# First groups of pairs issued between the last tables, in three banks each

### What does this kernel compute?

```python
norm = feat / max(norm2(feat), 1e-12)                 # 32 x 32 pixels, 256 channels
A = einsum("nc,cc,cm->nm", norm, W, norm.T)           # likeness of every pixel to every pixel
top = argmax(A.reshape(n, 32, 32), axis=-1)           # best pixel in each of 32 rows
x = local_feat[row, top]                              # (n, 32 rows, c)
y = depthwise_conv1d(x, conv_w, 7 taps, valid) + conv_b   # 26 positions
y = (y - mean(y)) / sqrt(var(y) + 1e-5) * gamma + beta
y = where(y >= 0, y, 0.01 * y)                        # then the mean over the 26 positions
out = mean(y)                                         # per pixel, added to the residual
```

### What was edited?

Groups 0 to 3 (pairs 0 to 7) are put behind tables 17, 19, 21 and 23 in the order of TensorE and ScalarE, and one table later in that of VectorE; in GpSimd's order they stay behind all tables. From table 16 on the tables rotate over banks 3, 4 and 7 and the early pairs over banks 0, 1 and 2. The second tile's near stages move to tables 18, 20, 22 and 24. GpSimd's products take the first eight places of the ring once, and then share four.

```diff
@@ -46,6 +46,9 @@
 
 TOK_BANK, SMALL_BANK = 4, 7
 Y_BANKS, NEAR_BANK = 5, 5
+EARLY_GROUPS = {17: 0, 19: 1, 21: 2, 23: 3}
+EARLY_PAIRS = 2 * len(EARLY_GROUPS)
+MIXING = min(EARLY_GROUPS) - 1
 
 ALL_PAIRS = TILES * PAIRS
 GROUPS = ALL_PAIRS // 2
@@ -58,10 +61,29 @@
 NEAR_STAGES = {"sim0": 0, "sim1": 1, "turn": 3, "count": 4}
 NEAR_BEFORE = 9
 
-NEAR_FIRST = {7: (0, "sim0"), 9: (0, "sim1"), 11: (0, "turn"), 13: (0, "count"), 19: (1, "sim0"), 22: (1, "sim1")}
-NEAR_SECOND = {0: "turn", 2: "count"}
+NEAR_FIRST = {7: (0, "sim0"), 9: (0, "sim1"), 11: (0, "turn"), 13: (0, "count"), 18: (1, "sim0"), 20: (1, "sim1"), 22: (1, "turn"), 24: (1, "count")}
 KEYS_AFTER = [3, 4, 5, 6]
 LOWER_FROM = [5, 8]
+
+
+def pair_bank(g):
+
+    return g % 3 if g < EARLY_PAIRS else (g - EARLY_PAIRS - 2) % Y_BANKS
+
+
+def table_bank(n):
+
+    return TABLE_BANKS[n % 4] if n < MIXING else [3, 4, 7][n % 3]
+
+
+def g_place(n):
+
+    return n if n < EARLY_PAIRS else EARLY_PAIRS + n % 4
+
+
+def last_before(place, n):
+
+    return max((m for m in range(n) if place(m) == place(n)), default=None)
 
 
 def near_start(tile):
@@ -112,7 +134,7 @@
     return steps, after
 
 
-def conv_order():
+def conv_order(lag):
 
     items = []
 
@@ -120,12 +142,15 @@
         items.append(("table", n))
         if n in KEYS_AFTER:
             items.append(("keys", KEYS_AFTER.index(n)))
+        if lag and n - lag in EARLY_GROUPS:
+            items.append(("group", EARLY_GROUPS[n - lag]))
         if n in NEAR_FIRST:
             items.append(("near", *NEAR_FIRST[n]))
-    for p in range(GROUPS + SUM_LAG + 2):
+        if not lag and n in EARLY_GROUPS:
+            items.append(("group", EARLY_GROUPS[n]))
+    done = sum(n + lag < F_TABLES for n in EARLY_GROUPS)
+    for p in range(done, GROUPS + SUM_LAG + 2):
         items.append(("group", p))
-        if p in NEAR_SECOND:
-            items.append(("near", 1, NEAR_SECOND[p]))
         for tile in range(2, TILES):
             items.extend(("near", tile, stage) for stage, n in NEAR_STAGES.items() if p == near_start(tile) + n)
     return items
@@ -370,15 +394,12 @@
         def load_block(k):
             return x_pix[:, k, :], d["x"][:, k * STRIDE:(k + 1) * STRIDE, :]
 
-        def pair_bank(g):
-            return g % Y_BANKS
-
         def sum_of(tile):
 
             return ps[:, NEAR_BANK if tile == TILES - 1 else SMALL_BANK, tile % 2 * C:(tile % 2 + 1) * C]
 
         N_CONSTS = 3
-        order = conv_order()
+        order, vector_order, pool_order = [conv_order(lag) for lag in (0, 1, F_TABLES)]
         pool_steps, added_after = additions()
 
         def wait_slot(eng, q):
@@ -790,19 +811,20 @@
             def table(n):
 
                 i, q = divmod(n, 4)
-                bank = ps[:, TABLE_BANKS[n % 4], :]
-                if n >= 4:
-
-                    if summed_on_pe(n - 4):
-                        pe.wait_ge(S["f_lo_ready"], n - 3)
+                bank = ps[:, table_bank(n), :]
+                before = last_before(table_bank, n)
+                if before is not None:
+
+                    if summed_on_pe(before):
+                        pe.wait_ge(S["f_lo_ready"], before + 1)
                     else:
-                        pe.wait_ge(S["g_summed"], on_vector(n - 4))
+                        pe.wait_ge(S["g_summed"], on_vector(before))
                 rng = slice(q * TERMS, (q + 1) * TERMS)
                 ins = mm(bank, of_tile(i, q), row_terms[rng, :], start=True, stop=not summed_on_pe(n))
                 if summed_on_pe(n):
 
                     pe.wait_ge(S["g_ready"], n + 1)
-                    ins = mm(bank, ident[:], g_ring[:, n % GR, :], start=False, stop=True)
+                    ins = mm(bank, ident[:], g_ring[:, g_place(n), :], start=False, stop=True)
                 ins.then_inc(S["table_ready"], 1)
 
             def keys(n):
@@ -849,11 +871,12 @@
                     pe.wait_ge(ot_mixed[u], (tile // 2 + 1) * 2 * 16)
                 if tile == 0:
                     pe.wait_ge(S["f_lo_ready"], 2 * a + 2)
-                if g in TABLE_BANKS:
-                    pe.wait_ge(S["f_lo_ready"], F_TABLES)
-                if g >= Y_BANKS:
-
-                    pe.wait_ge(S["z_even" if g % 2 else "z_odd"], (g - Y_BANKS) // 2 + 1)
+                before = last_before(pair_bank, g)
+                if before is not None:
+
+                    pe.wait_ge(S["z_odd" if before % 2 else "z_even"], before // 2 + 1)
+                elif pair_bank(g) in TABLE_BANKS:
+                    pe.wait_ge(S["f_lo_ready"], max(n for n in range(F_TABLES) if table_bank(n) == pair_bank(g)) + 1)
                 y = ps[:, pair_bank(g), :]
                 first = ot[:, u, a // 2 if a % 2 == 0 else a // 2 + 1, :]
                 second = ot[:, u, a // 2 + 1, :] if a % 2 == 0 else ot_mix[:, u, a // 2, :]
@@ -1189,7 +1212,7 @@
                 if tile is not None:
                     take_sum(tile)
 
-            for kind, *n in order:
+            for kind, *n in vector_order:
                 {"table": table, "keys": keys, "near": near, "group": group}[kind](*n)
 
         @block.scalar
@@ -1510,15 +1533,16 @@
                     pool.wait_ge(S["f_mixed_first"], 2 * 16)
                 if n == 11:
                     pool.wait_ge(S["f_mixed_rest"], 2 * 16)
-                if n >= GR:
-                    pool.wait_ge(S["f_lo_ready"], n - GR + 1)
+                before = last_before(g_place, n)
+                if before is not None:
+                    pool.wait_ge(S["f_lo_ready"], before + 1)
                 if a % 2 == 0:
                     src, pat = feat[:, a // 2 + ch, :], ch
                 elif ch == 0:
                     src, pat = feat[:, a // 2 + 1, :], 2
                 else:
                     src, pat = f_mixed[:, a // 2, :], 3
-                g = g_ring[:, n % GR, :].rearrange("p (o c) -> p o c", o=2)
+                g = g_ring[:, g_place(n), :].rearrange("p (o c) -> p o c", o=2)
                 G.tensor_tensor(g, w_taps[:, 2 * pat:2 * pat + 2, :], src.unsqueeze(1).broadcast_to([P, 2, C]), ALU.mult).then_inc(S["g_ready"], 1)
 
             def add(g):
@@ -1556,7 +1580,7 @@
                 if p == GROUPS + ADD_LAG:
                     finish(TILES - 2)
 
-            for kind, *n in order:
+            for kind, *n in pool_order:
                 if kind == "table":
                     table(*n)
                 elif kind == "group":
```

More of the change, by code:

```diff
@@ L295, in build @@
         g_ring = z_ring[:].rearrange("p s u n -> p (s u) n")
-        GR = 2 * ZR
         acc = sb("acc", [P, 2, 2 * C])
@@ L1125, in low @@
                 dve.wait_ge(S["f_hi_ready"], n + 1)
-                src = ps[:, TABLE_BANKS[n % 4], :] if summed_on_pe(n) else g_ring[:, n % GR, :]
+                src = ps[:, table_bank(n), :] if summed_on_pe(n) else g_ring[:, g_place(n), :]
                 V.tensor_tensor(f_lo[:, n // 2, n % 2, :], src, f_hi[:, n // 2, n % 2, :], ALU.subtract).then_inc(S["f_lo_ready"], 1)
@@ L1132, in table @@
                     dve.wait_ge(S["table_ready"], n + 1)
-                    g = g_ring[:, n % GR, :]
-                    V.tensor_tensor(g, g, ps[:, TABLE_BANKS[n % 4], :], ALU.add).then_inc(S["g_summed"], 1)
+                    g = g_ring[:, g_place(n), :]
+                    V.tensor_tensor(g, g, ps[:, table_bank(n), :], ALU.add).then_inc(S["g_summed"], 1)
                 for k in ([n - 1] if n else []) + ([n] if n == F_TABLES - 1 else []):
@@ L1350, in table @@
                     act.wait_ge(S["table_ready"], n + 1)
-                    src = ps[:, TABLE_BANKS[n % 4], :]
+                    src = ps[:, table_bank(n), :]
                 else:
                     act.wait_ge(S["g_summed"], on_vector(n))
-                    src = g_ring[:, n % GR, :]
+                    src = g_ring[:, g_place(n), :]
                 A(f_hi[:, n // 2, n % 2, :], src, ACT.Copy).then_inc(S["f_hi_ready"], 1)
```

### What does the profiler show before the change?

The page is one execution under the profiler, slowest core; times in us unless marked ns, Lnnn a source line. Parts: engine busy times, 40 slices in busy tenths (PEclk is TensorE's granted clock), DMA queues, the critical chain, the costliest instruction groups (busy, mean ns, idle before and its releaser), DMA issues.

```text
span 346.8 us, 7289 instructions; the slowest of 8 cores (345.7 to 346.8 us)
## 1 busy us (share of the span) xinstructions
PE 314.8 (91%) x2578; PEld 181.3 (52%) x2578; DVE 271.9 (78%) x628; ACT 263.2 (76%) x777; POOL 243.5 (70%) x266
## 2 busy tenths in 40 slices
PE   4998899999999989799999989998999999997864
PEld 3794566666666648694333434444444444353333
DVE  2687896978779655849999789797989888988774
ACT  1247796868668664068644699999999999999992
POOL 6351896658545475949999127878887878787985
PEclk9999999999999999789999999999999999999998
DMA  5451040522304012020000000001000010000000
GB/s 135 140 113 43 4 47 3 89 47 44 58 1 61 3 32 62 0 60 31 2 1 23 0 11 15 16 20 28 15 2 23 16 26 15 24 17 24 15 2 31
DMA packets 9577, 11.25 MB, mean 32 GB/s; under 512 B 1594, under 2 KB 7748, under 8 KB 9540
## 3 DMA queue, kind: packets, MB, share of 16 engines
q1 hardware_dynamic: 8448, 10.17, 13.5%
q10 hardware_dynamic: 1092, 0.61, 0.7%
HBM read 3.69 MB, written 1.06 MB: 14 GB/s over the span
## 4 chain that ended last, share of the span: by engine, by line
PE 46%; ACT 26%; DVE 18%; DMA 4%; issue 3%; POOL 2%; SPq 1%; DVEq 0%
ACT junk L1372 13%; ACT z_ring L1384 8%; PE ps L805 6%; PE ps L490 4%; PE ps L682 4%; PE ps L492 4%; PE ps L491 4%; DVE z_ring L1185 3%; PE ps L618 2%; PE ps L666 2%; PE ps L638 2%; PE ps L801 2%; DMA x_pix<-in_x 2%; PE ps L652 2%; DVE mx L999 2%
## 5 line engine op out<-in xcount | busy, mean ns | idle before, releaser
L1532 POOL TENSOR_TENSOR acc<-z_ring,acc 128x512 f32<-128x512 f32 x69 | 87.9, 1275 | 23.0 <-ACT z_ring L1384 16.6
L1185 DVE SCALAR_TENSOR_TENSOR z_ring<-ps,ssq,rows_bc 128x256 f32<-128x256 f32 x208 | 86.3, 478 | 1.8
L1372 ACT ACTIVATE junk<-ps 128x256 f16<-128x256 f32 x208 | 80.9, 462 | 1.0 <-PE ps L863 0.7
L1384 ACT ACTIVATE z_ring<-z_ring 128x1024 f32<-128x1024 f32 x51 | 58.6, 1155 | 0.0
L1372 ACT ACTIVATION_READ_ACCUMULATOR junk<-ps 128x1 f32 x208 | 57.1, 287 | 0.0
L1465 POOL TENSOR_TENSOR big<-big,rz 128x512 f32<-128x512 f32 (+1 forms) x25 | 25.7, 1026 | 33.0 <-DVE rz L1014 32.6
L860 PE MATMUL ps<-big,ot 128*128 128x512 f16 x104 | 39.5, 380 | 7.1 <-DVE z_ring L1185 7.1
L861 PE MATMUL ps<-big,ot 128*128 128x512 f16 x104 | 39.4, 379 | 0.0
L1268 ACT ACTIVATE big<-ps 64x512 f32<-64x512 f32 x49 | 28.8, 587 | 3.4 <-PE ps L652 3.1
L1522 POOL TENSOR_TENSOR z_ring<-w_taps,feat 128x512 f32<-128x512 f32 x20 | 27.1, 1377 | 5.1 <-ACT feat L1311 5.1
L999 DVE TENSOR_REDUCE mx<-ps 128x8 f32<-128x512 f32 (+1 forms) x25 | 16.8, 671 | 15.7 <-PE ps L618 15.7
(11 more groups left out here) (207 smaller groups left out, 795.5 us busy)
## 6 DMA issues: line engine op xcount, KB each, us to landing
z_ring<-z_ring SPq DMA_DIRECT2D x6, 256.0 KB, 4.1
ot_mix<-ot SPq DMA_DIRECT2D x16, 96.0 KB, 2.1
out<-out_sb SPq DMA_DIRECT2D x8, 128.0 KB, 2.1
feat<-in_w_qkv SPq DMA_DIRECT2D x1, 768.0 KB, 8.7
res_even<-z_ring SPq DMA_DIRECT2D x3, 256.0 KB, 4.0
w_taps<-taps_apart SPq DMA_DIRECT2D x12, 64.0 KB, 3.3
res_odd<-z_ring SPq DMA_DIRECT2D x3, 256.0 KB, 3.9
x_pix<-in_x SPq DMA_DIRECT2D x4, 128.0 KB, 5.4
```

Source lines behind the costliest of these rows:

```text
L1185: last = V.scalar_tensor_tensor(z_ring[:, slot, u, at], ps[:, pair_bank(2 * p + u), at], ssq[:, slot, 2, n:n + 1], rows_bc[:, 0, :], ALU.m ...
L1372: last = A(junk[:, g % 4 * 2 + o, :], ps[:, pair_bank(g), o * C:(o + 1) * C], ACT.Square, accum_out=ssq[:, g // 2 % ZR, 0, n:n + 1])
L1384: A(z, z, ACT.Prelu, alpha=NEG_SLOPE).then_inc(S["l_ready"], 1)
L1532: G.tensor_tensor(acc[:, u, :], *terms, ALU.add).then_inc(S["l_added"], 1)
```

### How long did it take before?

| | us |
|---|---|
| median of 3 runs | 348.24 (348.14 to 348.81) |
| profiled execution, its own time | 348.62 |
| its span on the slowest core | 346.8 |
| TensorE busy | 314.8 (91%) |
| VectorE busy | 271.9 (78%) |
| ScalarE busy | 263.2 (76%) |
| GpSimd busy | 243.5 (70%) |

### What was predicted before the run?

ScalarE's start of group 4 decides: 205.9 us before, 208.9 after (VectorE's chain to 207.8, pair 8 0.9, handovers 0.2). Those 3.0 us stay to the end, giving 351.2 us, range 347.8 to 353.2.

### What happened to the run time?

The kernel now needs 2.8% more time.

The kernel got slower: 358.53 us against 348.34 us before (six runs each), a ratio of 1.0282 with a 95% interval of 1.0261 to 1.0303. One of the six runs after was disturbed (520.65 us) and is not in the ratio, and the other five lie between 357.08 and 358.98 us, with a median of 358.33 us. The forecast was 351.2 us with a range to 353.2 us. The profiled execution took 358.74 us, with a span of 356.9 us on the slowest core.

The account below looks back on a forecast made before the run.

Parts of the forecast that it names:

- The wait at table 16: TensorE at table 16: no wait forecast for its bank, only perhaps 0.5 us lost near there to GpSimd's fewer places.
- the smaller ring: GpSimd's products near table 16: fewer places cost perhaps 0.5 us, included in the forecast; its later additions have slack.
- TensorE at full clock throughout: TensorE's work among the tables: priced with the clock at 1.00, such as 7 us of early pairs and 0.9 us for pair 8.
- Pair 8 waits for the low halves behind group 3 and the count: VectorE's chain from group 2's end (about 200.5) to table 24's low half (207.8), which frees pair 8 on TensorE.
- From group 4 on the order is the old one, so the delay stays: After the tables: ScalarE is nearly always busy from group 4, so its 3.0 us later start carries to the end.
- The strongest way to the other side: VectorE runs its 17 us without waits, group 4 starts near 204.9, kernel takes 347.2 us; chance of faster 0.20.
- the ten us of ScalarE's work that the change moves: Four groups moved among the tables, where ScalarE is busy 2 of 5 us, would take some 10 us off its later work.

### Why was the prediction wrong?

The direction was right, and the size was not: 351.2 us was forecast, with a range of 347.8 to 353.2 us, and 358.5 us was measured. Two steps failed: a wait of TensorE at table 16 that the forecast did not have, and TensorE's clock, which it took as full throughout.

**Main cause.** The change makes TensorE wait in two new places inside and behind the tables, and in or behind each wait its clock falls to half (0.50 granted; on six of eight cores at the first, on all eight at the second). About half of the loss is the waits and the longer chain, and half is the clock. From the first table to the last ramp over a whole group, the slowest core went from 180.0 to 191.0 us. With small matmuls that nobody reads put into the two gaps, so that the clock stayed full and the waits stayed as they were, it was 185.4 us, and the kernel took 354.0 instead of 358.5 us: 5.5 of the 11.0 us are the clock. Of the 5.4 us left at full clock, 4.8 us stand where ScalarE starts group 4, where the forecast had 3.0 us, 0.5 us come between groups 4 and 5, and 0.1 us behind.

**The wait at table 16: missed.** The forecast let TensorE reach table 16 with no more than 0.5 us lost to the smaller ring. But with three banks in rotation from table 16 on, that table takes bank 4, last held by table 14, while in the kernel before it took the bank of table 12. TensorE stood idle for 1.45 us until the low half of table 14 was written. With only the rotation changed, so that table 16 follows table 13, the gap was 0.17 us, group 0 came 1.2 us sooner than on the cores that had kept their clock, and the kernel took 354.9 us.

**TensorE at full clock throughout: missed.** The forecast priced all of TensorE's work by rows with the clock at 1.00. After the gap of 1.45 us it was 0.50 to 0.66 from 184 to 190 us on the slowest core. Two matmuls that add a table took 2.08 us instead of 1.12 us, and group 0 came 3.0 us later there (32.1 us after the first table) than on two of the eight cores that kept their clock (29.2 us). With the gap gone, no core fell there. At the second gap, of 4.1 us, all eight fell, and pairs 8 and 9 took 1.7 us each on the slowest core instead of 0.9 us. The Trainium skill, in TensorE: Matmul & The Clock Gate, section Part 1: The HAM clock gate, says that "the default state is throttled, and activity releases the throttle", with two states of 1.2 and 2.4 GHz. The trace agrees on the two states, as the granted clock is 0.50 or 1.00 but for the windows in which it changes. It agrees on activity too: the clock fell where TensorE was idle for 1.45 and 4.1 us, and matmuls that nobody reads in the same gaps were enough to keep it at 1.00.

**Pair 8 waits for the low halves behind group 3 and the count: right.** The forecast put 7.3 us between the end of group 2 on VectorE and the low half of table 24, as a chain through an addition, a high half, squares, ramp and root, a group and the count. On a core that kept its clock at table 16 it was 7.5 us (201.05 to 208.55 us). The chain began late, though: group 2 ended on VectorE 44.5 us after the first table, where the forecast had 42.9 us (200.5 less 157.6), and 1.2 of those 1.6 us are the wait at table 16. With VectorE told to write those low halves ahead of group 3 and the count, TensorE's gap shrank from 4.1 to 1.64 us and the kernel took 355.4 us. The forecast saw the wait, and not that a gap of that length on TensorE also slows what comes after it.

**"From group 4 on the order is the old one, so the delay stays": wrong in part.** The delay grew, but only up to group 5. From group 5 to the last ramp took 129.1 to 129.2 us before and 129.2 to 129.3 us after. From group 4 to group 5 took 2.6 us before, 3.6 to 4.4 us after, and 3.0 us with the fillers that kept the clock full, so the larger part is the half clock. The 0.5 us that are left fit a lead that was lost. Before, TensorE had finished the first pair of each of groups 1 to 4 some 0.7 to 1.9 us before ScalarE came to it. After, pair 8 is finished just as ScalarE starts on it, and a pair and a near stage on TensorE stand ahead of group 5. That last reading comes from the traces and was not tested alone.

**The strongest way to the other side**, 347.2 us if VectorE ran without waits, did not come about. (Its own sum is 0.4 us off: 17 us from 187 end at 204.0 and not at 204.4.) With both waits shortened (low halves first, and table 16 in another bank) the kernel took 351.9 us, still 1.1% over before. With fillers in what was left of the last gap too, and the clock full, group 4 came 49.5 us after the first table, 1.1 us behind the kernel before, and the last ramp 3.0 us behind. So the ten us of ScalarE's work that the change moves do not come back at the end, even with the clock full: the pairs are ready early, but the tables finish later by as much, and ScalarE waits there. It had written the last high half 38.6 us after the first table before, and 49.3 us after it in the changed kernel with fillers. Of the 3.0 us, 1.7 us come between groups 4 and 5, where TensorE waited 1.07 us for the second tile's count, which that experiment had itself put later on VectorE. How the rest divides between the moved work and the lost lead stays open.

### What carries over to other kernels?

Before work is mixed into a stretch where TensorE is always busy, look for every wait the new order gives it, those of a rotation of banks that changes length in mid-course above all: the first user after the switch may follow its bank's last user more closely than any other. Price a gap on TensorE at its length plus what the slower clock adds behind it (here 1.45 us of idle time cost 1.2 us on two cores and 4.2 us on the slowest). An engine with idle time (ScalarE, busy 2 of 5 us) gives nothing back while what it needs comes from full ones: sum the chain up to the point where the old order resumes. And where fillers are to keep the clock, size them by the trace, as too many cost what they save (10 and 32 of them ran over the same gaps and gave 357.5 us, 5 and 16 gave 354.0 us).

### What was not expected of the hardware?

- A gap of 1.45 us was enough for the granted clock to fall to half on six of eight cores of the same execution, and not on the other two, with the same instructions and waits. With VectorE's order alone changed, which leaves this gap as it is, seven of eight fell behind it. With both waits shortened, cores 1, 2 and 3 fell behind a gap of 1.64 us and the other five did not. What tells the cores apart stays open. So a short gap spreads the cores (352.7 to 356.9 us), and the slowest sets the time.
- With the gaps filled, group 4 started within 0.02 us of the same offset on all eight cores (53.13 to 53.15 us), so the spread came from the clock alone.
- A filler matmul in float32, 128 by 128, shows as two instructions of 0.11 to 0.12 us each; 32 of them took 7.3 us.
